# Transposed scores directly behind scores in a fused attention and expert kernel

**Profiler page.** The page is one execution under the profiler, slowest core; times in us unless marked ns, Lnnn a source line. Parts: engine busy times, 40 slices in busy tenths (PEclk is TensorE's granted clock), DMA queues, the critical chain, the costliest instruction groups (busy, mean ns, idle before and its releaser), DMA issues.

```text
span 844.4 us, 21926 instructions
## 1 busy us (share of the span) xinstructions
PE 755.9 (90%) x8123; PEld 466.8 (55%) x8123; DVE 545.3 (65%) x1174; ACT 394.2 (47%) x679; POOL 333.3 (39%) x499
## 2 busy tenths in 40 slices
PE   5788999989888899996989769999999999959896
PEld 3444555545555555553356436677777777526454
DVE  6666788888888888876556766433333333537676
ACT  4135566556555556654644633444444444313231
POOL 7132335575674454453331340121121222556661
PEclk9779999999999999999999999999999999979998
DMA  5654556655654454445320232898988898433632
GB/s 176 170 155 134 176 171 178 182 141 141 166 163 140 130 149 127 144 125 158 97 83 24 79 116 65 157 168 168 170 163 168 163 166 158 132 105 96 205 119 76
DMA packets 164234, 118.26 MB, mean 140 GB/s; under 512 B 108450, under 2 KB 143522, under 8 KB 164132
## 3 DMA queue, kind: packets, MB, share of 16 engines
q1 hardware_dynamic: 146564, 82.44, 40.9%
q0 software_dynamic: 9552, 26.10, 10.1%
q10 hardware_dynamic: 8016, 8.33, 3.0%
HBM read 52.78 MB, written 38.14 MB: 108 GB/s over the span
## 4 chain that ended last, share of the span: by engine, by line
PE 54%; DVE 22%; issue 7%; another core or an unknown queue 5%; DMA 4%; ACT 4%; POOL 2%; SPq 2%; DVEq 0%; ACTq 0%; POOLq 0%
PE ps_st L1903 14%; PE ps_st L1475 11%; DVE mx L1008 9%; PE ps_m L1918 8%; PE ps_st L1115 4%; PE ps_m L1486 3%; PE ps_o L1486 2%; PE ps_o L1166 2%; PE ps_m L1189 2%; PE ps_st L1134 1%; DVE arena L1064 1%; PE ps_m L1176 1%; DMA qk_scratch<-arena 1%; PE ps_m L1265 1%
## 5 line engine op out<-in xcount | busy, mean ns | idle before, releaser
L1008 DVE TENSOR_REDUCE mx<-ps_st 128x4 f32<-128x1024 f32 x128 | 155.6, 1217 | 44.8 <-PE ps_st L1134 25.5
L811 ACT ACTIVATE p<-ps_st 128x1024 f32<-128x1024 f32 x128 | 131.2, 1025 | 90.0 <-PE ps_st L1150 77.7
L1903 PE MATMUL ps_st<-fwh,p 128*128 x568 | 137.9, 313 | 1.7 <-DMA p<-expert_rows 1.7
L1676 POOL DMA_DIRECT2D sorted_out<-p x71 | 38.4, 541 | 184.3 <-ACT p L1733 180.7
L1903 PE MATMUL ps_st<-fwl,p 128*128 x284 | 88.8, 313 | 0.0
L1407 POOL DMA_INDIRECT expert_rows<-hrow,slot x64 | 64.0, 1001 | 58.5 <-DVE slot L1398 37.7
L1115 PE MATMUL ps_st<-maskq,identb 64*64 64x512 bf16 x512 | 53.8, 411 | 27.3 <-DVE mx L1008 20.7
L1903 PEld LDWEIGHTS ps_st<-fwh,p 128*128 128x128 f16 x568 | 55.5, 98 | 28.5 <-issue 2.1
L1475 PE MATMUL ps_st<-q,arena 128*128 128x512 f16 x264 | 62.9, 392 | 6.0 <-issue 3.5
L1684 POOL DMA_INDIRECT p<-sorted_out,xn x52 | 53.0, 1019 | 33.1 <-DVE xr L1804 16.0
L1475 PE MATMUL ps_st<-qk,arena 128*128 128x512 f16 x264 | 60.3, 381 | 3.8 <-issue 1.6
(11 more groups left out here) (237 smaller groups left out, 1755.1 us busy)
## 6 DMA issues: line engine op xcount, KB each, us to landing
arena<-ffn_dram SPq DMA_DIRECT2D x20, 544.0 KB
sorted_out<-p POOLq DMA_DIRECT2D x71, 128.0 KB, 3.0
qk_scratch<-arena SPq DMA_DIRECT2D x32, 256.0 KB
qk<-qk_scratch SPq DMA_DIRECT2D x44, 128.0 KB, 3.0
arena<-ctx_dram SPq DMA_DIRECT2D x16, 256.0 KB
hT_dram<-hT ACTq DMA_DIRECT2D x16, 256.0 KB, 2.5
out_dram<-xr SPq DMA_DIRECT2D x16, 256.0 KB
xr<-x_dram SPq DMA_DIRECT2D x7, 512.0 KB, 4.2
```

Of the source, the lines that this page charges most:

```text
L811: eng.activation(expo[n % 4][:, :, :], ps_st[pair["T", n]][:, :].rearrange("p (h q) -> p h q", h=4), ACT.Exp, scale=SCALE).then_inc(s_e, 1)
L1008: eng.tensor_reduce(mx[b % 2][:, qt, :].rearrange("p (h g j) -> p h g j", h=2, g=HG)[:, :, hg, :], ps_st[pair["S", 8 * b + n]][:, :].rearr ...
L1903: last = mm(o[:, 0:INTER], xgT[k % NXG][:, xl, dc, :], (fwh, fwl)[wl][:, bass.ds(e, 1), w0 + dc * INTER:w0 + (dc + 1) * INTER], start=dc = ...
```

**Timings so far.**

| what | value |
|---|---|
| time, median of three runs (lowest to highest) | 844.69 us (844.59 to 855.33) |
| the profiled execution's own time | 846.52 us |
| its span in the trace | 844.4 us |
| TensorE busy | 755.9 us (90%) |
| VectorE busy | 545.3 us (65%) |
| ScalarE busy | 394.2 us (47%) |
| mean granted TensorE clock, of full speed | 0.971 |

**Computes.**

```
q, k, v = (layernorm(x) @ Wq + bq), (ctx @ Wk + bk), (ctx @ Wv + bv)    # split into 16 heads
scores = where(mask == 0, -1e9, q @ k.T / sqrt(16))
attn = softmax(scores)
x = x + (attn @ v) @ Wo + bo
x = x + experts(layernorm(x))      # top 2 of 8, and a shared expert
```

**Change tried.** TensorE runs the transposed scores directly behind the scores in all units that have both, so that the further piece comes behind both. ScalarE takes the exponential of such a unit ahead of the copies of the unit's further piece. In units at the end of the attention that have transposed scores and no scores, the old order stays. The arithmetic is the same, and so are all buffers and semaphores.

```
--- before.py
+++ after.py
@@ -718,6 +718,17 @@
                     eng.wait_ge(s_st, 8 * (NB - 1)) if n else eng.wait_ge(s_v, NB)
                 eng.activation(f_hi[n % 2][rows, c, :], hf[k % 2][rows, :], ACT.Copy).then_inc(moe.f_hh, 1)
 
+            def exponential(st):
+
+                n = 8 * st[0] + st[1]
+                eng.wait_ge(s_st, n + 1)
+                if n >= 4:
+                    eng.wait_ge(s_pv, (n - 4) // 2 + 1)
+                if n == 3:
+                    eng.wait_ge(s_gl, 1)
+                eng.activation(expo[n % 4][:, :, :], ps_st[pair["T", n]][:, :].rearrange("p (h q) -> p h q", h=4), ACT.Exp,
+                               scale=SCALE).then_inc(s_e, 1)
+
             def values_out(b):
 
                 eng.wait_ge(s_v, b + 1)
@@ -762,6 +773,9 @@
                         eng.activation(awh[:, WV:WO], wv32[:, :], ACT.Copy).then_inc(s_awh, 1)
                         eng.wait_ge(s_small, 64)
                         eng.activation(gh[:, :, :], g32[:, :, :], ACT.Copy).then_inc(s_gh, 1)
+                    s, st, pv = units(i, u)
+                    if s and st:
+                        exponential(st)
                     for kind, b in uses(i, u):
                         if kind == "ht" and i >= NB:
                             turned_rows_out(b)
@@ -800,16 +814,8 @@
                         eng.wait_ge(s_id, 16)
                         eng.activation(identb[:, :], ident[:, :], ACT.Copy).then_inc(s_idb, 1)
                         eng.activation(identh[:, :], ident[:, :], ACT.Copy).then_inc(s_idb, 1)
-                    _, st, pv = units(i, u)
-                    if st:
-                        n = 8 * st[0] + st[1]
-                        eng.wait_ge(s_st, n + 1)
-                        if n >= 4:
-                            eng.wait_ge(s_pv, (n - 4) // 2 + 1)
-                        if n == 3:
-                            eng.wait_ge(s_gl, 1)
-                        eng.activation(expo[n % 4][:, :, :], ps_st[pair["T", n]][:, :].rearrange("p (h q) -> p h q", h=4), ACT.Exp,
-                                       scale=SCALE).then_inc(s_e, 1)
+                    if st and not s:
+                        exponential(st)
                     for b in now("v", i, u):
                         if b >= 3:
                             values_out(b)
@@ -1252,6 +1258,8 @@
                         shared_piece(i, u)
                     if s:
                         scores(*s)
+                    if st and s:
+                        scores_t(*st)
                     for kind, b in uses(i, u):
                         if kind == "o":
                             wait_bank(eng, (kind, b))
```

**Effect.** The kernel now needs 2.1% more time.

The changed kernel takes 862.32 us (median of ten runs, 857.56 to 868.17) against 845.44 us for the kernel before on the same chip (840.10 to 855.33). The ratio is 1.0206, with a 95% interval of 1.0162 to 1.0250; it is taken without the slow executions (of the changed kernel those of 868.08 and 868.17 us), so it is not quite the quotient of the two medians. The changed kernel is slower, clear of the noise; whether by more than 2% the interval leaves open. The two profiled executions lie closer together, 854.98 against 846.52 us, with spans of 852.8 and 844.4 us. The traces can therefore explain 8 to 10 us of the 17; the rest is a spread between executions that no trace here shows. In these two executions the mean granted TensorE clock was 0.974 after and 0.971 before, so it is not the cause of their difference.

A forecast was written before the change was run, and what follows sets the result against it. In the attention stage TensorE was nearly full (35.9 of 40 us), VectorE close behind (32.6), so time could move only through TensorE's idle time. 844.7 - 12 + 16 gave about 848 us, between 828 and 866.

The forecast's parts named there:

- first gain: Attention stage: exponential no longer behind copies waiting for a projection; of the 10 us wait for it, say 7 go.
- second gain: Units also running the values product, 64 of 128: one switch of TensorE's tiling saved; at most 11 us, counted 5.
- Its cost: Attention stage: later projections and transposes delay ScalarE's copy, VectorE's subtraction and next maximum; up to 27 us, counted 16.
- the unit forecast: Unit with the transposes of x: copy from 257.99 to about 259.0, subtraction 258.62 to 259.6, next maximum up to 1 us later.
- The rival: Attention stage: VectorE's slack absorbs later subtractions, exponential waits and switches go altogether, about 824 us; faster by over 2%: 0.2.

**Why the prediction's direction was right and its size was not.**

The main cause of the loss, as far as the runs show it: pieces that TensorE used to run between scores and transposed scores (transposes, projections) now reach VectorE later, because they run behind the transposed scores and because ScalarE copies them behind an exponential of 1.02 us. VectorE takes its steps in a fixed order and is busy for 33 of 40 us, so it stands idle for them and its next maximum, for which the next scores wait, comes later. In the 320 us from 100 to 420 its waits for such pieces rose from 12.7 to 34.2 us, while its waits in front of a maximum fell from 22.3 to 11.5; TensorE's wait for the maxima rose from 12.4 to 41.4 us. The last maximum came 10.5 us later, and the end 8.4 us later in the trace. Ten runs of each gave 862.3 against 845.4 us; what lies between these 17 us and the traces is not explained.

How far this is shown differs by piece. For the transposes xt and ct an edit shows it: with VectorE's subtractions of these two put off behind the next maximum, the unit behind them fell from 3.43 to 2.58 us. For the output projection o it is read from the traces alone. For the projections q and k, the largest part, it is mixed with something else: 15.1 of VectorE's 20.0 us of wait for them, and 9.3 of 11.3 before, stand at six copies in each kernel that ScalarE started late because TensorE's semaphore, the signal that the projection is finished, rose 1.6 to 3.0 us after its recorded end (last section). What the change would cost without these late semaphores no run shows.

- The prediction's first gain, that the transposed scores would stop waiting for the exponential, came true: 8.0 to 1.3 us in that stretch, against 7 us counted over the stage.
- Its second gain, fewer switches of TensorE's tiling, was counted as 5 us of the kernel's time. In seven batches with the full clock in both kernels TensorE's busy time did fall, from 156.8 to 153.1 us, but its idle time rose from 15.8 to 29.7 us, so no part of the fall was seen at the end. (Over the whole kernel the busy time fell by 12.3 us, in part by a higher granted clock at the start.)
- Its cost was placed rightly, at the copy and the subtraction behind the exponential: in the unit forecast, the copy starts 1.04 us behind the start of the transposes (0.69 before), VectorE idles 0.71 us for it, and the next maximum comes 0.79 us later, where up to 1 us was forecast.
- The step that failed is the size of that cost over the stage. The prediction took 27 us at most, let TensorE's own work cover part, and counted 16. TensorE's wait for the maxima rose by 29.0 us in four fifths of the stage alone, and VectorE waited 21.5 us more for late pieces. The prediction counted the transposes xt and the projection o, and put ct, q and k at nothing without a reason, though ScalarE copies these three as well. VectorE's wait for q and k grew from 11.3 to 20.0 us, for xt and ct together from 0.1 to 7.9, for o from 1.4 to 6.3.
- The sum forecast about 848 us, 0.4% slower, as the small difference of a gain of 12 and a cost of 16 us; that it fell on the measured side owes something to luck. The measured time lies 14 us above it, near the upper end of the range of 828 to 866 us.
- The rival, that VectorE has slack enough and about 824 us come out, failed for the same reason. It was half true early: from the first exponential of batch 0 to that of batch 3, with hardly any output projection and no routing yet, the changed kernel took 65.0 us against 66.6 (from 20 to 60 us its granted clock was 0.83 against 0.76, so not all of that need be the order's).

The runs bear out the interplay, not one place. TensorE's order alone gave 1.052 of before and ScalarE's order alone 1.032, against 1.021 for both, so neither engine's half is the harmless one. With the old order in the units of xt, ct and k the ratio fell to 1.010 (1.006 to 1.014), about half of the loss; in its trace about a third came back (the last maximum 7.6 us later than before, not 10.5). Putting off the subtractions of xt and ct alone left the ratio at 1.024, since the units of q and k grew by 1.6 us together. How the rest of the loss is shared between o, q, v and the routing is open, as is the part that TensorE's late semaphores have in it.

**What to carry to other kernels.**

When work is moved ahead on the busiest engine, ask what it moves behind, and follow that work to the in-order engine that consumes it: a saving on TensorE is worth nothing where VectorE's next step stands behind a result that now comes later. Add up the waits of the second-busiest engine too: its work did not change here, so they show where the 10 us went by which the stage grew, which TensorE's busy time does not. In a tight pipeline of in-order engines a wait that is removed in one unit tends to stand in the next, so an edit is judged by the whole period, and the orders of two engines are changed together: here each half alone was slower (1.052 and 1.032 of before) than both (1.021).

**What the runs showed of the hardware.**

In the kernel before, ScalarE stalls around the units of q and k in most batches between 190 and 390 us, for up to 5.1 us, and the profile names no engine that releases it ("remote"). The end of one projection of q, ScalarE's copy of it, and a load that the sync engine issued:

```profile
263.43 0.27 PE L1195 MATMUL ps_m<-anyr,bhl 128*128 128x256 f16 x1
```

```profile
266.71 0.60 ACT L786 ACTIVATE arena<-ps_m 128x512 f16<-128x512 f32 x1 [5.11 <-remote]
```

```profile
260.43 0.47 SPq L498 DMA_DIRECT2D arena<-ffn_dram  x1
```

The trace's record of semaphores tells what ScalarE waits for. The semaphore that TensorE raises with the last matmul of this projection rises at 266.69 us, just before the copy starts, but 3.0 us after the recorded end of that matmul (263.70). In the next two batches the delay is 3.0 us again, and in five batches of the changed kernel it is 2.7 us; in ten of the 16 batches of the kernel before it is under 0.3 us. VectorE's "remote" waits for the scores have the same sign: at 263.75 us its maximum starts when the semaphore of the scores rises, 1.66 us after their recorded end. Whether TensorE is held up there or its ends are recorded too early (the profile models them), and by what, the trace does not show.

The stall ends 6.3 us after the 544 KB load of expert weights is issued, here and again in the next two batches, 6.6 to 6.7 us after it in four batches in a row of the changed kernel, and 4.8 to 4.9 us after it with the subtractions of xt and ct put off. But in the two batches that follow in the kernel before it ends 5.5 and 7.1 us after the load, and one stall of 2.8 us ends 27.8 us behind the last load. That the stalls belong to the load is thus not shown: no run moved the load.

From 260 to 262 us one packet of each of the two instruction queues moves as well; in the next two such stalls (285 to 292 and 310 to 317 us) the second queue moves none. The Trainium skill, "Runtime: NRT & Kernel Launch", section "Instruction fetch mechanics", says that each engine refills its instruction memory in blocks of 16 KiB through a DMA queue of its own. The first queue of this case agrees in size (1.13 MB in 69 packets, about 16 KB each), the second does not (0.27 MB in 33, about 8 KB); that any engine waits for such a block no run here shows, and the stall of ScalarE above ends with TensorE's semaphore.
